# Layer 1's low parts dealt out anew between GpSimd and VectorE in a fused attention and expert kernel

## What was changed

GpSimd takes the low parts of units 0 to 11 and of the odd units 13 to 23 instead of the odd units 1 to 35: 18 before and after. VectorE takes all others, 46 before and after. ScalarE makes its two passes for GpSimd's units and one for the rest. The places in all engines' orders are new. TensorE's matmuls of zeros are 69 instead of 88, and ScalarE's copy "column" moves from the first place of its order to place 140, into its midst. Of the new table the steps of the unit's layers and the early ones are shown.

```diff
--- before.py
+++ after.py
@@ -68,6 +68,8 @@
 STORED = tuple(range(2 * UPB, STORE)) + tuple(range(2 * UPB))
 EXTRA = STORE - 2 * UPB
 
+POOL_LOW = tuple(range(12)) + tuple(range(13, 24, 2))
+
 FIRST_OVER = 24
 SECOND_OVER = 32
 
@@ -78,111 +80,109 @@
 
 
 PLAN = {
-    "busy": (0, 1, 2, 3, 4, 5, 6, 7, 8, 9, 10, 11, 12, 13, 14, 15, 16, 17, 18, 19, 20, 21, 22, 23, 24, 26, 27, 28, 29,
-        30, 31, 32, 33, 34, 36, 37, 38, 39, 41, 42, 43, 44, 45, 46, 47, 48, 49, 52, 54, 55, 56, 57, 61, 64, 65, 66,
-        67, 68, 69, 71, 72, 76, 78, 79, 80, 81, 82, 83, 85, 86, 89, 90, 91, 92, 94, 95, 96, 97, 99, 100, 101, 102,
-        103, 106, 107, 108, 109, 110),
-    "sum": (25, 35, 50, 51, 53, 73, 98, 117, 124, 132, 136, 139, 154, 162, 174, 179, 182),
-    "wr_mean": (40,),
...
-    "layer1": (111, 112, 115, 116, 121, 123, 126, 129, 134, 138, 143, 144, 147, 149, 155, 157, 166, 167, 170, 171,
-        180, 181, 186, 187, 194, 197, 199, 204, 208, 210, 214, 215, 220, 222, 228, 230, 235, 238, 243, 249, 250, 253,
-        266, 267, 271, 276, 280, 285, 286, 291, 292, 297, 306, 309, 312, 316, 318, 328, 330, 333, 335, 338, 340, 351),
...
-    "layer2": (114, 119, 122, 125, 128, 131, 133, 137, 141, 145, 148, 152, 156, 159, 161, 165, 169, 172, 176, 178,
-        184, 189, 192, 195, 200, 205, 207, 212, 213, 218, 219, 225, 227, 231, 233, 242, 246, 251, 257, 258, 264, 272,
-        273, 278, 281, 287, 288, 293, 300, 301, 305, 310, 313, 315, 319, 326, 329, 332, 336, 339, 344, 353, 356, 359),
...
-    "route_T": (239,),
...
+    "busy": (0, 1, 2, 3, 4, 5, 6, 7, 8, 9, 10, 11, 12, 13, 14, 15, 16, 17, 18, 19, 20, 21, 22, 23, 24, 25, 26, 27,
+        28, 29, 30, 31, 32, 33, 34, 35, 36, 37, 38, 39, 40, 41, 43, 44, 45, 46, 49, 50, 51, 52, 53, 54, 58, 59, 60,
+        63, 64, 69, 70, 71, 72, 73, 74, 75, 76, 80, 81, 82, 86),
+    "sum": (42, 48, 55, 56, 57, 88, 89, 101, 107, 115, 120, 135, 136, 145, 151, 158, 159),
+    "wr_mean": (47,),
...
+    "layer1": (92, 93, 94, 97, 100, 103, 106, 109, 116, 117, 123, 124, 127, 131, 137, 140, 148, 149, 154, 157, 162,
+        165, 166, 169, 175, 176, 185, 189, 191, 195, 198, 203, 204, 209, 212, 213, 220, 225, 229, 230, 233, 234, 241,
+        245, 246, 252, 255, 262, 263, 275, 276, 282, 283, 286, 292, 296, 301, 302, 312, 317, 319, 321, 327, 330),
...
+    "layer2": (96, 98, 102, 105, 108, 111, 114, 118, 122, 125, 130, 133, 138, 143, 147, 150, 153, 156, 161, 164, 168,
+        171, 174, 178, 179, 187, 190, 194, 197, 201, 202, 207, 211, 215, 221, 222, 226, 231, 232, 239, 240, 247, 248,
+        253, 254, 265, 266, 270, 277, 278, 284, 285, 293, 294, 299, 300, 307, 308, 318, 320, 325, 326, 336, 337),
...
+    "route_T": (217,),
...
-    "low1": (57, None, 63, None, 71, None, 80, None, 94, None, 99, None, 107, None, 112, None, 123, None, 127, None,
-        135, None, 139, None, 142, None, 149, None, 152, None, 156, None, 158, None, 163, None, 169, 172, 173, 175,
-        185, 187, 191, 194, 197, 201, 204, 210, 211, 216, 221, 223, 228, 231, 234, 237, 240, 249, 251, 254, 257, 260,
-        264, 272),
...
-    "stored_low_odd": (174, 180, 186, 189, 192, 199, 207, 213, 219, 225, 242, 245, 247, 262, 263, 266, 270, 275),
...
-    "column": (0,),
...
-    "relu1": (32, 33, 36, 41, 42, 46, 48, 52, 58, 59, 63, 65, 69, 71, 74, 78, 85, 86, 89, 93, 99, 100, 103, 106, 109,
-        113, 119, 120, 125, 127, 129, 133, 135, 139, 144, 148, 150, 157, 161, 167, 173, 174, 181, 184, 186, 191, 193,
-        197, 198, 202, 207, 209, 212, 215, 217, 219, 221, 229, 230, 232, 235, 237, 242, 248),
...
-    "pick": (0, 1, 2, None, None, 7, 8, 10, 13, 15, 17, 19, 21, 23, 27, 29, 31),
...
+    "low1": (None,) * 12 + (100, None, 111, None, 120, None, 128, None, 131, None, 133, None, 136, 139, 145, 150,
+        152, 154, 155, 158, 159, 162, 165, 166, 169, 172, 175, 176, 183, 188, 189, 193, 196, 200, 201, 208, 212, 217,
+        221, 224, 225, 227, 237, 238, 243, 246, 252, 256, 259, 260, 267, 268),
...
+    "stored_low_odd": (179, 182, 190, 198, 202, 203, 214, 220, 230, 234, 247, 249, 251, 255, 263, 270, 272, 276),
...
+    "column": (140,),
...
+    "relu1": (30, 31, 36, 37, 41, 44, 46, 50, 55, 57, 61, 63, 68, 71, 79, 81, 85, 88, 94, 95, 97, 100, 102, 105, 108,
+        111, 119, 123, 124, 129, 131, 136, 137, 144, 148, 151, 156, 160, 165, 166, 170, 176, 177, 180, 182, 187, 188,
+        195, 196, 203, 204, 210, 211, 212, 219, 220, 221, 222, 230, 235, 236, 237, 242, 244),
...
+    "pick": (0, 1, 2, None, None, 6, 8, 13, 16, 20, 21, 25, 28, 29, 32, 34, 36),
...
-    "low1_pool": (12, 14, 16, 18, 20, 22, 24, 26, 28, 30, 32, 33, 35, 36, 37, 39, 40, 42),
...
-    "weigh_stored": (43, 44, 45, 48, 49, 50, 52, 53, 55, 56, 58, 59, 60, 63, 64, 65, 67, 68, 70, 71, 72, 74, 75, 76,
-        77, 79, 80, 81, 82, 83, 84, 85, 87, 88, 90, 91),
...
+    "low1_pool": (11, 12, 14, 15, 17, 18, 19, 22, 23, 24, 26, 27, 31, 33, 35, 37, 38, 39),
...
+    "weigh_stored": (43, 44, 45, 46, 49, 50, 51, 52, 53, 55, 56, 59, 60, 61, 64, 65, 66, 68, 69, 71, 72, 73, 74, 75,
+        76, 79, 80, 81, 82, 83, 87, 88, 89, 90, 91, 93),
...
 }
 
 VECTOR_STEPS = ("prm_var", "stats", "var", "newton", "centre", "k_copy", "top", "gate_sum", "se_in", "se_relu", "gate", "x1",
@@ -374,7 +374,7 @@
 
         def on_pool(u):
 
-            return u < STORE and u % 2 == 1
+            return u in POOL_LOW
 
         def pooled_low(u):
 
@@ -687,9 +687,9 @@
                         pool.wait_ge(piece_used, len(PIECES))
                         pool.tensor_tensor(wo_lo[:], wo_raw[:], wo_hi[:].bitcast(F32), ALU.subtract).then_inc(wo_lo_ready, 1)
                     if s == "low1_pool":
-                        u = 2 * b + 1
+                        u = POOL_LOW[b]
                         pool.wait_ge(h1_hi_ready, u + 1)
-                        pool.tensor_tensor(h1_lo[:, 1], h1_raw[:, pooled_low(u) % 2], h1_hi[:, 1].bitcast(F32),
+                        pool.tensor_tensor(h1_lo[:, u % 2], h1_raw[:, pooled_low(u) % 2], h1_hi[:, u % 2].bitcast(F32),
                                            ALU.subtract).then_inc(h1_lo_pool_ready, 1)
                     if s == "weigh_stored":
                         a = STORED[b]
```

More of the change, by code:

```diff
@@ L87 @@
[L87 to L96, removed]
[3 rows of a table removed]
-    "logits": (113, 168, 206, 232),
[3 rows of a table removed]
-    "logits_T": (120, 173, 209, 234),
-    "route_T": (239,),
@@ L106 @@
[L106 to L114, removed]
@@ L115 @@
-    "var": (4, 9, 14, 19, 20, 29, 44, 54, 62, 69, 78, 84, 93, 103, 113, 121, 128),
+    "busy": (0, 1, 2, 3, 4, 5, 6, 7, 8, 9, 10, 11, 12, 13, 14, 15, 16, 17, 18, 19, 20, 21, 22, 23, 24, 25, 26, 27,
[3 more added lines that the diff above has]
+    "wr_mean": (47,),
+    "proj": (61, 110, 139, 180),
@@ new lines @@
+    "key_rows": (67, 113, 155, 188),
+    "weights_T": (62, 65, 68, 77),
+    "scores": (66, 112, 144, 183),
+    "se1": (78, 119, 160, 192),
+    "se2": (79, 121, 163, 193),
+    "attn_T": (83, 126, 167, 196),
+    "values": (84, 85, 128, 129, 170, 172, 199, 200),
+    "x1_T": (87, 91, 132, 134, 173, 177, 205, 206),
+    "xn_T": (90, 104, 141, 142, 181, 182, 214, 216),
[3 rows of a table added]
+    "logits": (95, 146, 184, 208),
[3 rows of a table added]
+    "logits_T": (99, 152, 186, 210),
+    "route_T": (217,),
+    "route_parts": (218, 219),
@@ new lines @@
+    "spread": (223, 224, 227, 228),
+    "layer3_stored": (235, 236, 244, 249, 250, 251, 256, 257, 260, 261, 267, 268, 269, 279, 280, 281, 287, 295, 297,
+        298, 309, 310, 311, 313, 314, 322, 323, 324, 331, 332, 335, 338, 339, 341, 342, 343),
+    "layer3": (None,) * 36 + (237, 238, 242, 243, 258, 259, 264, 271, 272, 273, 274, 288, 289, 290, 291, 303, 304,
+        305, 306, 315, 316, 328, 329, 333, 334, 340, 344, 345),
+    "stats": (0, 1, 2, 3, 4, 5, 6, 7, None, 10, 11, 12, None, 15, 16, 18, 24, 25, 26, 27, 38, 40, 41, 42, 51, 52, 53,
+        54, 56, 57, 58, 59, 60, 61, 62, 64, 67, 68, 69, 70, 74, 75, 77, 80, 81, 87, 88, 89, 91, 92, 93, 94, 99, 103,
+        104, 105, 108, 109, 112, 113, 115, 116, 117, 119),
@@ L116 @@
+    "var": (8, 9, 13, 19, 20, 30, 43, 55, 63, 65, 71, 82, 95, 96, 107, 114, 121),
     "wr_centre": (17,),
-    "prm_var": (18,),
+    "prm_var": (14,),
     "newton": (21, 22),
[L119 to L127, removed]
@@ L128 @@
-    "norm_t": (49, 55, 111, 143, 162),
-    "xn_low": (53, 66, 119, 120, 147, 148, 167, 168),
[4 rows of a table removed]
[L134 to L138, removed]
-    "stored_low_odd": (174, 180, 186, 189, 192, 199, 207, 213, 219, 225, 242, 245, 247, 262, 263, 266, 270, 275),
-    "weigh": (None,) * 36 + (176, 177, 181, 182, 188, 193, 195, 200, 202, 209, 214, 215, 220, 224, 227, 230, 233, 236,
-        239, 246, 250, 252, 256, 259, 265, 271, 274, 277),
@@ L142 @@
-    "low2": (None,) * 36 + (178, 179, 183, 184, 190, 196, 198, 203, 206, 212, 217, 218, 222, 226, 229, 232, 235, 238,
-        241, 248, 253, 255, 258, 261, 267, 273, 276, 279),
-    "add_experts": (205, 208, 243, 244, 268, 269, 278, 280),
```

(73 more changed lines are left out.)

## The computation

```python
x = x + conv(ln_c(x))                 # attention over channels, with a gate: per batch (4 of them)
t = tokens(x)                         # per core and batch: 1024 tokens of 128 channels
xn = ln_t(t)
w = softmax(mean_over_batch(xn) @ Wr + br)          # the router, needs all 4 batches
h = relu(bn1(einsum('bfd,edh->bfeh', xn, W1) + b1)) # layer 1, 8 experts
h = relu(bn2(einsum('bfeh,ehk->bfek', h, W2) + b2)) # layer 2
y = einsum('bfeh,ehd->bfed', h, Wo) + bo            # layer 3
t = t + einsum('bfed,fe->bfd', y, w)
```

## Baseline

| what | value |
|---|---|
| time, median of 3 runs (lowest to highest) | 244.13 us (243.47 to 244.14) |
| profiled execution, span of its slowest core (core 3) | 246.0 us |
| spans of all its cores | 240.7 to 246.0 us |
| busy of core 3: TensorE, VectorE, ScalarE, GpSimd | 229.0, 199.5, 168.3, 141.4 us |
| low parts of layer 1 on VectorE (46), on GpSimd (18), mean of one | 681 ns, 1282 ns |
| a TensorE matmul in the chain of waits, from 214.6 to 217.5 us and from 217.9 us | 0.43 us, 0.23 us |

### Its profile

One profiled execution on the slowest core, in us unless ns is written; L12 is line 12 of the kernel. 1 busy time (PEld: TensorE's weight loads), 2 busy tenths in 40 slices (PEclk: granted clock), 3 DMA queues, 4 the chain that ended last, 5 costly groups with the idle time before them and its releaser, 6 DMA issues.

```text
span 246.0 us, 5049 instructions; the slowest of 8 cores (240.7 to 246.0 us)
## 1 busy us (share of the span) xinstructions
PE 229.0 (93%) x1651; PEld 179.4 (73%) x1651; DVE 199.5 (81%) x508; ACT 168.3 (68%) x423; POOL 141.4 (57%) x190
## 2 busy tenths in 40 slices
PE   8498999999999999999999989799999999399994
PEld 8487879866777886778767765576877777388883
DVE  0676889999998999477554964998999899989883
ACT  2168881588697699968999898564765656157740
POOL 4236432267565646722426445999999999652520
PEclk9979999999999999999999999999999999989999
DMA  7999999806969191000200006940020000100022
GB/s 223 267 310 320 241 331 352 296 23 199 308 199 304 44 288 35 3 0 3 89 0 3 1 0 114 267 128 14 0 86 2 0 0 1 63 25 0 1 85 85
DMA packets 7489, 28.95 MB, mean 118 GB/s; under 512 B 976, under 2 KB 1064, under 8 KB 5544
## 3 DMA queue, kind: packets, MB, share of 16 engines
q1 hardware_dynamic: 7464, 28.64, 37.7%
HBM read 26.51 MB, written 2.13 MB: 116 GB/s over the span
## 4 chain that ended last, share of the span: by engine, by line
PE 60%; DVE 21%; DMA 7%; ACT 6%; issue 4%; SPq 1%; ACTq 0%; DVEq 0%
DMA table_sb<-table 7%; PE ps L746 5%; PE ps L725 5%; PE ps L841 5%; PE ps L749 5%; DVE bn L1159 5%; PE ps L728 4%; PE ps L747 4%; PE ps L726 4%; DVE stored_lo L1324 4%; PE ps L854 3%; PE ps L785 3%; PE ps L780 2%; DVE ps L1331 2%; DVE h_lo L1338 2%
## 5 line engine op out<-in xcount | busy, mean ns | idle before, releaser
L699 POOL TENSOR_TENSOR h<-h,w_buf 128x512 f32<-128x512 f32 x36 | 48.2, 1371 | 4.5 <-ACT w_buf L1120 4.5
L1159 DVE BATCH_NORM_STATS2 bn<-ring 128x6 f32<-128x256 f32 x124 | 43.1, 411 | 8.7 <-DMA ring<-x_pos 8.5
L692 POOL TENSOR_TENSOR h_lo<-h_raw,h_hi 128x512 fp32r<-128x512 f32 x18 | 23.1, 1282 | 26.8 <-ACT h_hi L1077 26.8
L1079 ACT ACTIVATE h_hi<-ps 128x512 fp32r<-128x512 f32 x46 | 27.5, 598 | 14.2 <-PE ps L749 10.3
L1319 DVE SCALAR_TENSOR_TENSOR h_lo<-ps,h_hi 128x512 fp32r<-128x512 f32 x46 | 31.2, 681 | 5.4 <-ACT h_hi L1079 5.1
L703 POOL TENSOR_TENSOR stored_lo<-h,stored_hi 128x512 fp32r<-128x512 f32 x18 | 25.6, 1423 | 15.0 <-ACT stored_hi L1096 14.9
L1096 ACT ACTIVATE stored_hi<-h 128x512 fp32r<-128x512 f32 x36 | 22.4, 632 | 13.2 <-PE ps L785 8.2
L1324 DVE TENSOR_TENSOR stored_lo<-h,stored_hi 128x512 fp32r<-128x512 f32 x18 | 26.2, 1454 | 4.3 <-ACT stored_hi L1096 4.3
L1089 ACT ACTIVATE h<-ps,prm 128x512 f32<-128x512 f32 x36 | 24.5, 687 | 6.2 <-PE ps L749 5.7
L725 PE MATMUL ps<-xn_hi,w_hi 128*128 128x512 f32 x64 | 27.8, 434 | 0.9 <-DVE h_lo L1319 0.9
L746 PE MATMUL ps<-h_hi,w_hi 128*128 128x512 f32 x64 | 28.1, 440 | 0.1
(11 more groups left out here) (159 smaller groups left out, 506.0 us busy)
## 6 DMA issues: line engine op xcount, KB each, us to landing
ring<-x_pos SPq DMA_DIRECT2D x15, 1024.0 KB, 7.2
w_buf<-route_rows SPq DMA_DIRECT2D x12, 256.0 KB, 8.4
x<-x_chan SPq DMA_DIRECT2D x4, 512.0 KB, 11.1
x_own<-x_own_in SPq DMA_DIRECT2D x4, 512.0 KB, 12.9
out<-x SPq DMA_DIRECT2D x8, 256.0 KB, 2.1
ring<-x_pos SPq DMA_DIRECT2D x2, 512.0 KB, 13.9
w_T_sb<-w_T SPq DMA_DIRECT2D x2, 512.0 KB, 15.6
wqk_sb<-wqk_T SPq DMA_DIRECT2D x1, 512.0 KB, 17.3
```

What stands on the lines that cost most here:

```text
L699: pool.tensor_tensor(h2[a][:], h2[a][:], w_buf[:, e, columns(j)], ALU.mult).then_inc(stored_weighed, 1)
L1159: op = dve.bn_stats(bn6[:, n % 2, h], chunk_view(k)[:, h].rearrange("p c j -> p (c j)"))
```

## Expected

The chain of waits was taken as VectorE's to about 60 us, nearly all TensorE's to 134, ScalarE's from 135 to 144. Savings of 1.2 + 1.9 - 0.8 = 2.3 us gave 241.8 us, range 237.5 to 246.0.

## On the chip

The edit cost 0.74% of the run time.

| | kernel before | changed kernel |
|---|---|---|
| median of 4 runs (lowest to highest) | 243.89 us (243.47 to 244.14) | 245.31 us (245.07 to 246.52) |
| ratio, 95% interval | | 1.0074 [1.0045, 1.0103] |
| profiled execution, span of its slowest core (core 3 in both) | 246.0 us | 244.7 us |
| median span of the 8 cores in the profiled execution | 241.75 us | 241.45 us |

The account below looks back on a forecast made before the run.

Parts of the forecast that it names:

- one unit more: Behind the router: the new order leaves about one unit more, six matmuls at 0.23 us, 1.4 us in part, counted as 0.8 us.
- the tail: After the router: no work leaves it; the great uncertainty, since new orders may lose a 5.73 us VectorE subtraction or make another.
- ScalarE's second passes: Between 114 and 150 us: six passes of 0.63 us leave ScalarE's full stretch, 3.8 us; some half, 1.9 us, saved before the router.
- 1.2 us of VectorE's before 60 us: Early chain of waits, ended by VectorE: two layer 1 low parts, 0.59 and 0.60 us, leave the path, about 1.2 us saved.
- the 4.1 us of low parts: Six low parts of units 0 to 10 leave VectorE early, 6 x 0.68 = 4.1 us; six of units 25 to 35 join late.
- the rival for slower: TensorE paces the middle stage, relief buys nothing, and a second long subtraction idles it 3.8 us less overlap: about 247 us; slower 0.27.
- the long subtraction: After the router: one VectorE subtraction took 5.73 us beside GpSimd's multiplications, TensorE idle 3.8 us; new orders may lose it.

## Afterwards

### Why the prediction was wrong

The forecast was 241.8 us, 2.3 us faster; the changed kernel took 245.31 against 243.89 us, 0.7% slower, 3.7 us away from the forecast difference.

**The main cause.** The new order of GpSimd puts its 2.38-us subtraction for the low part of wo beside the router's subtraction on VectorE, which then takes 2.07 to 2.09 us instead of 0.22 on every core, on the path that everything behind the router waits for: 1.85 us. Moved out of the way, that one step brought the changed kernel from 245.19 to 243.36 us, from a ratio of 1.0054 to one of 0.9972; moved beside the router in the kernel before, it made that one 4.0 us slower in a single run. This is half of the 3.7 us; what the rest is, the paragraphs below say as far as the runs show it. The rule behind it is in the Trainium skill, "SBUF — State Buffer", section "SBUF: two separate sides": VectorE, with two inputs in SBUF, and GpSimd, where it reads SBUF, contend for one pair of ports, and the later of them is blocked for the whole instruction of the other. The traces agree: the held subtraction ends 0.08 to 0.09 us after GpSimd's, and a reduction with one input, beside the same step, keeps its 0.22 us.

**The step that failed.** The sum counted the work that changes its owner and priced the new orders only as "one unit more" behind the router, 0.8 us. It put at nothing, without a reason, what the new places of steps that keep their owner would run beside; this one step, moved from place 38 to 42 of GpSimd's order (a line that the shown part of the diff leaves out), measured 1.85 us. The change was known to make all engines' places new, and the profile before showed already, in the one 5.73-us subtraction and in the router's last product, 0.76 us beside a GpSimd operation, that VectorE pays for GpSimd's neighbourhood; the forecast looked for this only in the tail, where it did not come.

**ScalarE's second passes, half of 3.8 us off the path, and 1.2 us of VectorE's before 60 us: 3.1 us of relief before the router.** The direction was right, the sum too large: 1.5 to 2.3 of the 3.1 us were measured. ScalarE's busy time from 114 to 150 us fell from 33.83 to 30.58 us and it left the chain of waits there. The start of the router's subtraction, ahead of the hold-up, came 1.5 us earlier in the median of the cores (142.65 against 144.15 us); in three other profiles with the same order up to there, or nearly so, it came at 141.8, 142.0 and 142.2 us. The early part does not last: unit 3 ended layer 2 0.5 us earlier (61.3 against 61.75 us), but unit 11 2.4 us later (86.6 against 84.2) and unit 23 7.1 us later (123.45 against 116.35), since the new order puts attention steps first; the units catch up by unit 35, 1.2 us earlier. And of the 4.1 us of low parts that VectorE gave away early, part came back as further hold-ups: its 15 variance steps (TENSOR_SCALAR of 128x16, L1167) took 3.9 us in all on every core before, and 6.0 to 7.8 us after. One on core 0 took 0.85 us instead of the usual 0.17, and ended 0.03 us after two of GpSimd's low parts of early units, though it has only one input: one input does not always keep a step quick. What this costs in time was not tested.

**What came back at the router.** The router's last product started at 145.55 us in the median of the cores, before and after alike: from the start of the held subtraction to that product the slowed stretch took 2.9 us instead of 1.4 on core 0, and so ate the 1.5 us. Without the hold-up the stretch took 1.0 us and the product started at 142.85 us. The product itself took 0.23 us instead of 0.76, so that the router ended 0.55 us earlier than before (145.77 against 146.33 us): net of the old order's own hold-up, the new one adds 1.3 us on this path.

**One unit more behind the router, 0.8 us.** The size was about right: from the end of that product the median core took 95.8 us to its end, against 94.9 before. The reason given is not shown to be the cause: by the tables, layer 1 of two units and layer 2 of one moved behind the router's result, nine matmuls and not six, and the same stretch holds the new waits for w_buf, which four cores have and four have not; that the size fits is in part luck.

**The tail and the rival for slower.** The rival had TensorE pace the middle and a second long subtraction, for about 247 us. Its side of the answer was right and its cause wrong: in the changed kernel's profiled execution no subtraction of a stored unit's low part took over 1.82 us on any core. The forecast's doubt whether new orders would lose the long subtraction was fair: in six profiles of kernels with the new order, or nearly so, 48 cores, none took over 1.84 us, while each of the three profiles with the old order, or nearly so, holds one of 5.72 to 5.73 us, on the core that ends last. This gain is not in the 0.7%.

**What stays open.** Over ten runs on one chip, and the runs of the kernel before beside them, the fastest, median and slowest core took 240.1, 240.8 and 242.1 us before, 239.2, 241.2 and 243.4 us in the changed kernel, and 237.1, 239.6 and 241.6 us with the step out of the way. So without the hold-up the fastest core wins 3.0 us, more than the forecast, the median one 1.2, and the slowest, which is the metric, only 0.5. In the profile with the step out of the way the cores that fall behind, one of each pair, are the ones that wait 0.7 to 1.6 us for the input ring at 92 us, and mostly 0.8 to 1.2 us for the transfer of the router's result (w_buf), which the new order wants some 4 us sooner after the router. They are also 1.2 to 1.8 us late from the first load of the kernel on; cores differ there before the change too (the first variance ended between 9.2 and 11.1 us).

In the changed kernel's own profile the slowest core, 3, had its first load 1.65 us before core 2, was 1.8 us behind it at the router, with waits of 1.1 and 1.6 us for the ring on the way, and waited 2.4 us for w_buf. Behind that wait TensorE, idle for 2.3 us, was granted 1.2 GHz, the lower of its two levels, for eight matmuls, 0.43 us apart instead of 0.23: an estimated 8 x 0.2 = 1.6 us more. The profile with one load of the input ring started earlier has the same on its core 5; the repeated changed kernel and the one with the step out of the way have it on no core.

That the later waits make the slowest core's time was not shown: an attempt to take both away removed them but set VectorE a new wait of 1.8 us on every core, and gave 243.62 us. The Trainium skill, "HBM Reference", section "Specifications (TRN2)", says that the two cores of a pair share the bandwidth of one memory domain. The pattern by pairs fits; no run here measured a pair's traffic.

### What to carry to other kernels

When a change lays out orders anew, price not only the work that moves between engines but what each step of the path will now run beside: look for long GpSimd operations on SBUF that come next to short VectorE operations with two SBUF inputs, and count the whole rest of the long one. Give a step without a deadline, like the low part of a weight, a place where the other engine has nothing urgent, and check what it meets there, since moving it off one victim put it on another. And with eight cores read the spread of the spans: a gain of 3 us on the fastest core was worth 0.5 us in the metric.

### What was unexpected of the hardware

Size does not protect the victim: a subtraction of 8x128 elements, 0.28 us alone, took 1.62 us beside GpSimd's 128x1024 one, and one of 128x64 took 2.08 or 2.48 instead of 0.22, according to how much of the other was left. The held operation ends 0.07 to 0.16 us after the one that holds it, on every core, in each of these three placements and in the kernel before, where the router's last product took 0.76 us beside a GpSimd subtraction of 128x512.

The hold can outlast the operation that began it: the 5.73-us subtraction of the kernel before, 128x512 elements and 0.68 us at its shortest, started beside a row of GpSimd's operations that followed one another without a pause, and ended 0.54 us after the last of them. Two other profiles have the same, with 5.72 and 5.73 us.
